# Two mixtures of experts: slots given out in two lots, with row scatters and gathers placed between other steps

### What does this kernel compute?

```python
def _moe(x, ln_w, ln_b, router_w, expert_wv, expert_proj):        # layer 1, E = 4
    h = _layernorm(x, ln_w, ln_b)
    expert_idx = jnp.argmax(h @ router_w, axis=-1)
    for e in range(E):
        gate_raw, value = jnp.split(h @ expert_wv[e], 2, axis=-1)
        y = gate_raw * jax.nn.sigmoid(gate_raw) * value @ expert_proj[e]
        out = out + jnp.where((expert_idx == e)[..., None], y, 0.0)

def _L2_ffn_ref(x, centroids, W1, b1, W2, b2):                    # layer 2, E = 8
    gates = jax.nn.sigmoid(u @ centroids.T)
    topk_vals, topk_idx = jax.lax.top_k(gates, 2)
    mask = jnp.zeros_like(gates).at[jnp.arange(n)[:, None], topk_idx].set(topk_vals)
    gates = mask / jnp.sum(mask, axis=-1, keepdims=True)
    h = gelu(jnp.einsum('nd,edf->enf', u, W1) + b1[:, None, :])
    out = jnp.einsum('ne,end->nd', gates, jnp.einsum('enf,efd->end', h, W2) + b2[:, None, :])
```

### Which lines change?

The slots are given out in two lots: tiles 0 to 11 (rounds 0 to 2) while the last dense round runs, tiles 12 to 15 after it. The counting on PE is now one small matmul per tile and matrix, accumulated in PSUM, in place of two wide ones and a prefix sum on DVE. The second lot continues the experts' blocks of the first and opens new blocks behind them. The scatters of the first lot are placed between the steps of POOL's last dense round; the gathers of tiles 4 to 15 are placed between the steps of POOL's first round of the next stage; only the gathers of tiles 0 to 3 stand ahead of it. SP issues the first four expert weight loads once the first lot's table is there, ahead of the sorted tiles, and loads these in groups of four tiles into two buffers while the experts run. Clearing the `vbd3` blocks now comes ahead of m2's gathers. The buffers move so that these things have room.

```diff
+PART_TILES = [slice(0, TILES - TPG), slice(TILES - TPG, TILES)]
+EXPERTS, PICKS = {"m1": E1, "m2": E2}, {"m1": 1, "m2": 2}
...
+        y_l1 = region_c[:, 2048:4096].rearrange("p (t d) -> p t d", t=TILES)
...
-        slots_in = region_b[:, 0:SLOT_TILES2 * D].rearrange("p (t d) -> p t d", t=SLOT_TILES2)
-        slotsT = [region_b[:, 5120 + 128 * i:5248 + 128 * i] for i in range(RING)]
-        slot_y = [region_b[:, 5632 + 128 * i:5760 + 128 * i] for i in range(RING)]
-        gated = [region_b[:, 6144 + 512 * i:6656 + 512 * i] for i in range(AHEAD)]
+        slots_in = region_b[:, 0:1024].rearrange("p (t d) -> p t d", t=2 * TPG)
+        slotsT = [region_b[:, 1024 + 128 * i:1152 + 128 * i] for i in range(RING)]
...
-            def route(name, E, hot):
-
-                b = R_.claim(pe, 0, (name, "count"), "dve")
+            def route(name, part):
+                E, own = EXPERTS[name], PART_TILES[part]
+                hot = counted[name][:, own, :]
+                n = own.stop - own.start
+                b = R_.claim(pe, *part_key(name, part, "count"), "dve")
                 made = sig(name + "_hot", 0)
-                pe.wait_ge(made.sem, GROUPS * HALVES)
-                mm(b[:, 0:TILES * E], C["ones"], hot)
-                R_.fill(0, (name, "count"), mm(b[:, 256:256 + TILES * E], C["before"], hot))
-                b = R_.claim(pe, 0, (name, "table"), "dve")
-                pe.wait_ge(sig(name + "_table", 1).sem, 1)
-                R_.fill(0, (name, "table"), tr(b[0:32, 0:P], small[:, 0, 0:32]))
+                pe.wait_ge(made.sem, own.stop // T2)
+                for t in range(n):
+                    mm(b[:, 0:E], C["ones"], hot[:, t, :], t == 0, t == n - 1)
+                rank = b[:, 64:64 + n * E].rearrange("p (t e) -> p t e", t=n)
+                mm(rank, C["before"], hot, True, False)
+                for u in range(1, n):
+                    ins = mm(rank[:, u:, :], C["ones"], hot[:, :n - u, :], False, u == n - 1)
+                R_.fill(*part_key(name, part, "count"), ins)
+                yield
+                b = R_.claim(pe, *part_key(name, part, "table"), "dve")
+                pe.wait_ge(sig(name + "_table", 1).sem, part + 1)
+                R_.fill(*part_key(name, part, "table"), tr(b[0:1, 0:P], route_s[:, 20, 0:1]))
+                yield
 
...
+            def rounds(program, name):
+                for g in range(GROUPS):
+                    streams = [program(g, s, HALF[s]) for s in range(HALVES)]
+                    take_turns(*streams, *([route(name, 0)] if name and g == GROUPS - 1 else []))
+                if name:
+                    take_turns(route(name, 1))
+
+            rounds(program_d1, "m1")
             experts("m1", SLOT_TILES1, (("gate", "act"), ("val", "dve")))
-            for g in range(GROUPS):
-                take_turns(*(program_d2(g, s, HALF[s]) for s in range(HALVES)))
-            route("r2", E2, route_w[:, 5, :])
+            rounds(program_d2, "m2")
             experts("m2", SLOT_TILES2, (("up", "act"),))
-            for g in range(GROUPS):
-                take_turns(*(program_d3(g, s, HALF[s]) for s in range(HALVES)))
+            rounds(program_d3, None)
 
...
-            def route(own, name, E, picks, slots, table):
...
+            def route(own, name, part):
+                E, tiles = EXPERTS[name], PART_TILES[part]
+                n = tiles.stop - tiles.start
+                ranks, late, masked = (route_w[:, i, 0:n * E].rearrange("p (t e) -> p t e", t=n) for i in range(3))
+                sums = [route_s[:, i, 0:2 * E] for i in (0, 1)]
+                seen, blocks, shift, moved, more, ends, nb = (route_s[:, i, 0:E] for i in (2, 3, 4, 5, 6, 7, 8))
+                room, below = route_s[:, 9, 0:E], route_s[:, 10, 0:E]
+                table, begun, new, upto = route_s[:, 20, 0:1], route_s[:, 21, 0:1], route_s[:, 22, 0:1], route_s[:, 23, 0:1]
+
+                if part == 0:
+                    own.did(V.memset(route_s[:, 0:11, :], 0.0))
+                    own.did(V.memset(route_s[:, 20:24, :], 0.0))
+                b = R_.take(dve, *part_key(name, part, "count"))
+                own.sync()
+                own.did(V.tensor_tensor(more, b[:, 0:E], seen, ALU.add))
+                own.sync()
+                own.did(V.tensor_scalar(nb, more, 1.0 / P, 0.5 - 0.5 / P, ALU.mult, ALU.add))
+                own.sync()
+                own.did(V.tensor_scalar(nb, nb, MAGIC, None, ALU.add))
+                own.sync()
+                own.did(V.tensor_scalar(nb, nb, MAGIC, None, ALU.subtract))
+                own.sync()
+                own.did(V.tensor_tensor(sums[0][:, E:], nb, blocks, ALU.subtract))
+                own.did(V.tensor_scalar(room, blocks, float(P), None, ALU.mult))
                 own.sync()
                 k, step = 0, 1
+                while step < E:
+                    own.did(V.tensor_tensor(sums[1 - k][:, E:], sums[k][:, E:], sums[k][:, E - step:2 * E - step], ALU.add))
                     own.sync()
                     k, step = 1 - k, 2 * step
+                own.did(V.tensor_scalar(ends, sums[k][:, E:], begun, None, ALU.add))
+                own.sync()
+                own.did(V.tensor_scalar(below, ends, C["row"], None, ALU.is_le))
+                own.did(V.tensor_tensor(moved, ends, nb, ALU.subtract))
+                own.did(V.tensor_scalar(new, C["row"], begun, None, ALU.is_ge))
+                own.sync()
+                own.did(V.tensor_reduce(upto, below, AX, ALU.add))
+                own.did(V.tensor_scalar(moved, moved, float(P), None, ALU.mult))
+                own.sync()
+                own.did(V.tensor_scalar(upto, upto, float(E - 1), float(P), ALU.min, ALU.mult))
+                own.sync()
+                own.did(V.tensor_tensor(upto, upto, table, ALU.subtract))
+                own.sync()
+                own.did(V.scalar_tensor_tensor(table, upto, new, table, ALU.mult, ALU.add), sig(name + "_table", 1))
+
+                R_.done(own, *part_key(name, part, "count"), V.tensor_tensor(
+                    ranks, b[:, 64:64 + n * E].rearrange("p (t e) -> p t e", t=n), bc(seen.unsqueeze(1), [P, n, E]), ALU.add))
+                own.sync()
+
+                def per_expert(v):
+                    return bc(v.unsqueeze(1), [P, n, E])
+
+                if part == 0:
+                    own.did(V.tensor_tensor(ranks, ranks, per_expert(moved), ALU.add))
+                else:
+                    own.did(V.tensor_tensor(late, ranks, per_expert(room), ALU.is_ge))
+                    own.did(V.tensor_tensor(moved, moved, shift, ALU.subtract))
                     own.sync()
+                    own.did(V.tensor_tensor(late, late, per_expert(moved), ALU.mult))
+                    own.did(V.tensor_tensor(ranks, ranks, per_expert(shift), ALU.add))
                     own.sync()
+                    own.did(V.tensor_tensor(ranks, ranks, late, ALU.add))
+                own.sync()
+                for i, (pick, slot) in enumerate(zip(hots[name], slots_of[name])):
+                    own.did(V.tensor_tensor(masked, ranks, pick[:, tiles, :], ALU.mult))
                     own.sync()
+                    own.did(V.tensor_reduce(route_s[:, 12 + i, 0:n], masked, AX, ALU.add))
+                    own.sync()
+                    own.did(V.tensor_copy(slot[:, tiles], route_s[:, 12 + i, 0:n]), sig(name + "_slots", 0))
+                if part == 0:
+                    own.did(V.tensor_copy(shift, moved))
+                    own.did(V.tensor_copy(seen, more))
+                    own.did(V.tensor_copy(blocks, nb))
+                    own.did(V.tensor_copy(begun, ends[:, E - 1:E]))
+                    own.sync()
+                yield
+                if name == "m2" and part == 1:
+                    for i in range(2):
+                        shares = route_w[:, 0:2, :].rearrange("p a n -> p (a n)")[:, 0:TILES * E2].rearrange("p (t e) -> p t e", e=E2)
+                        own.did(V.tensor_tensor(shares, hot2[i][:, :, :], gates2[:, :, :], ALU.mult))
+                        own.sync()
+                        own.did(V.tensor_reduce(gate_of[i][:, :], shares, AX, ALU.add))
+                        own.sync()
+                b = R_.take(dve, *part_key(name, part, "table"))
+                R_.done(own, *part_key(name, part, "table"), V.tensor_copy(experts_of[part], b[0:1, 0:64]))
+                yield
 
...
+            def scatter(name, part, lead, pace):
+
+                yield from pause(lead)
+                picks = PICKS[name]
+                rows = [rows_of(slot) for slot in slots_of[name]]
+                pool.wait_ge(sig(name + "_slots", 0).sem, picks * (part + 1))
+                n = 0
+                for t in range(TILES)[PART_TILES[part]]:
+                    for row in rows:
                         G.indirect_dma_start(sorted_dram, row[t], xn_keep[:, t, :], None).then_inc(scattered(), 16)
+                        n += 1
+                        if n % pace == 0:
```

(143 more changed lines are left out.)

59 lines of the change are left out of this document (11 added, 48 removed).

### What did one profiled run look like?

One profiled execution on the slowest core, in us unless ns is written; L12 is line 12 of the kernel. 1 busy time (PEld: TensorE's weight loads), 2 busy tenths in 40 slices (PEclk: granted clock), 3 DMA queues, 4 the chain that ended last, 5 costly groups with the idle time before them and its releaser, 6 DMA issues.

```text
span 1687.7 us, 26756 instructions
## 1 busy us (share of the span) xinstructions
PE 1080.1 (64%) x10165; PEld 866.3 (51%) x10165; DVE 956.6 (57%) x2607; ACT 531.7 (32%) x1141; POOL 434.8 (26%) x571
## 2 busy tenths in 40 slices
PE   4637247677686775392444048609989899898562
PEld 2526125465564654392343037607767577676452
DVE  6585885656666565033666201119779697796611
ACT  2535344444354433131111025401412514224121
POOL 2020201223223123204111510176134051341213
PEclk7655567879797777696666569959999899898676
DMA  9000100000000000581000168610000000002053
GB/s 290 13 13 13 19 1 8 1 1 8 1 8 1 2 8 4 169 266 33 7 7 7 36 198 249 184 44 2 8 1 2 7 2 8 1 1 101 16 134 76
DMA packets 66286, 82.20 MB, mean 49 GB/s; under 512 B 17704, under 2 KB 53232, under 8 KB 65904
## 3 DMA queue, kind: packets, MB, share of 16 engines
q1 hardware_dynamic: 62064, 72.09, 14.0%
q0 software_dynamic: 4096, 8.40, 1.7%
HBM read 65.13 MB, written 15.34 MB: 48 GB/s over the span
## 4 chain that ended last, share of the span: by engine, by line
PE 46%; DVE 24%; POOL 10%; ACT 7%; DMA 6%; issue 6%; SPq 1%; DVEq 0%; POOLq 0%; ACTq 0%
PE psum L477 38%; PE psum L481 8%; DMA region_a<-e_dram 4%; POOL region_a L2322 3%; POOL sorted_dram L2314 3%; DVE stats L1371 3%; DVE soft L1757 2%; POOL rstd L2207 2%; ACT mT L1064 2%; DVE mx L1760 1%; DVE mv L1375 1%; ACT L1054 1%; SPq L2359 1%; DVE region_b L1970 1%; DVE xn L1381 1%
## 5 line engine op out<-in xcount | busy, mean ns | idle before, releaser
L477 PE MATMUL psum<-xnT,wd 128*128 128x256 f32 x608 | 167.0, 427 | 4.4 <-DVE soft L1757 4.4
L481 PE MATMUL psum<-consts,xn 128*128 128x128 f32 x128 | 39.1, 406 | 200.2 <-DVE xn L1381 199.7
L2205 POOL TENSOR_TENSOR veps<-mv,eps 128x2 f32<-128x2 f32 (+1 forms) x92 | 19.4, 211 | 523.8 <-DVE mv L1375 523.0
L1054 ACT ACTIVATE soft<-soft 128x512 f32<-128x512 f32 (+1 forms) x146 | 88.8, 608 | 197.6 <-POOL soft L2253 173.6
L2253 POOL TENSOR_TENSOR soft<-soft,mx 128x512 f32<-128x512 f32 x96 | 100.3, 1044 | 192.5 <-DVE mx L1760 192.5
L477 PEld LDWEIGHTS psum<-xnT,wd 128*128 128x128 f32 x608 | 124.5, 214 | 26.8 <-DVE soft L1757 7.6
L481 PEld LDWEIGHTS psum<-consts,xn 128*128 128x128 f32 x128 | 21.9, 171 | 216.4 <-issue 205.4
L1058 ACT ACTIVATE probsT<-psum 128x512 f32<-128x512 f32 (+1 forms) x170 | 90.1, 559 | 91.9 <-PE psum L481 82.2
L481 PE MATMUL psum<-consts,soft 128*128 128x128 f32 (+1 forms) x568 | 92.7, 290 | 40.4 <-DVE soft L1576 15.0
L477 PE MATMUL psum<-region_b,region_a 128*128 128x128 f32 (+1 forms) x680 | 90.8, 292 | 27.2 <-DMA region_a<-e_dram 26.7
L477 PE MATMUL psum<-mT,t_b 128*64 128x256 f32 (+1 forms) x960 | 98.0, 346 | 15.0 <-ACT t_b L1080 14.9
(11 more groups left out here) (373 smaller groups left out, 2439.5 us busy)
## 6 DMA issues: line engine op xcount, KB each, us to landing
region_a<-e_dram SPq DMA_DIRECT2D x39, 514.0 KB, 4.8
region_a<-e_dram SPq DMA_DIRECT2D x19, 768.0 KB, 4.5
wd<-wd_dram SPq DMA_DIRECT2D x1, 4454.0 KB, 24.1
region_b<-e_dram SPq DMA_DIRECT2D x1, 4096.0 KB, 13.3
ctxT<-ctxT_dram SPq DMA_DIRECT2D x15, 256.0 KB, 2.7
y_sorted_dram<-region_b SPq DMA_DIRECT2D x58, 64.0 KB, 4.4
region_b<-sorted_dram SPq DMA_DIRECT2D x13, 256.0 KB, 4.9
sorted_dram<-hpad SPq DMA_DIRECT2D x1, 3072.0 KB, 13.1
```

The lines of the kernel that those rows point to most:

```text
L477: return nc.tensor.matmul(o, l, r, start=start, stop=stop)
L481: return nc.tensor.transpose(o, i, ident[0:n, 0:n])
L1054: own.did(nc.scalar.activation(o, i, f, **k), sig_)
```

### How fast was the old version?

| what | before |
| --- | --- |
| median of 3 runs | 1685.15 us (1684.39 to 1689.62) |
| profiled execution, its own time | 1689.46 us |
| its span | 1687.7 us |
| mean granted TensorE clock | 0.777 of full speed |
| PE busy | 1080.1 us (64%) |
| DVE busy | 956.6 us (57%) |
| ACT busy | 531.7 us (32%) |
| POOL busy | 434.8 us (26%) |

### Faster or slower?

Faster: a run takes 3.6% less time than it did.

The changed kernel takes 1625.57 us (median of 4 runs, 1623.38 to 1633.04) against 1687.38 us before (4 runs, 1684.39 to 1690.06). The ratio is 0.9642, with a 95% interval of 0.9613 to 0.9670: 62 us less.

A forecast was written before the change was run, and what follows sets the result against it. Bound: POOL's row transfers, issued one by one while PE, DVE and ACT are idle. Savings of 105 us less 47 us added give 58 us net, 1685 to about 1627 us; range 1602 to 1655 us.

The forecast's parts named there:

- POOL's transfers are serial at 1.27 us each, and 36 scatters leave the line: Layer 1's in-line scatters shrink from 16 to 4, saving 15 us; layer 2's from 32 to 8, saving 30 us.
- 36 gathers leave the line, less the wait for the landing, and the clearing of `vbd3` moves ahead: Ahead of the next dense stages: gathers save 13 and 28 us after the landing wait; clearing blocks earlier gives 3.5 us.
- The head of the expert loops: Between last scatter and first expert matmul, most of 10 and 13 us goes, about 8 us each, partly paid back in loop.
- The first lot's counting: In each last dense round, 24 small matmuls and some DVE work, partly overlapped, add 13 us; 26 us in all.
- The second lot's counting: After the last dense round, counting with 8 matmuls in place of 2 adds 3 us twice.
- Transfers between the steps stand ahead of normalisations and delay them: In the dense rounds, 24 scatters and 12 or 24 transfers sit ahead of some normalisations, adding 15 us together.
- The way to the other side: In affected rounds, 72 moved transfers return as 91 us, plus 42 us of counting: 1713 us; chance of slower 0.03.

### Why was the prediction right?

The prediction was 1627 us with a range of 1602 to 1655; the kernel took 1625.57 us against 1687.38 us before. The main cause of the outcome is that POOL's row transfers left the line in which the other engines stand idle. With the gathers alone put back in line the kernel took 1660.6 us, 35 us more. With every part put back and only the counting in two lots left it took 1704.5 us, 79 us more; less the 35 us of the gathers and the 6 us of the early weights (1631.6 us without them) that leaves 38 us for the scatters. The counting of the first lots takes back some 26 us: it stands at the start of the last dense rounds of layers 1 and 2, and DVE and PE stand in it.

Point by point, each step of the prediction with its size in bold, and then what the two profiled executions and the runs showed (d1, d2 and d3 are the dense stages of layers 1 to 3, each in four rounds):

- **POOL's transfers are serial at 1.27 us each, and 36 scatters leave the line (45 us).** Right. From PE's last count to the last scatter the trace after has 12.3 in place of 26.2 us in layer 1 and 20.2 in place of 49.8 us in layer 2: 43.5 us, the dearer second routing included. What the prediction didn't see is why it is robust: with the first lot's scatters behind the last round, not between its steps, the kernel took 1631.8 us, only 6 us more (4 us by the traces), since POOL has nothing else to do from its last reciprocal root of the round on. What counts is that the slots are known early.
- **36 gathers leave the line, less the wait for the landing, and the clearing of `vbd3` moves ahead (44.5 us).** Right in kind and 3 us too high: 12.2 + 29.2 = 41.4 us from first gather to first transpose.
- **The head of the expert loops: weights already there, only two groups of sorted tiles ahead (8 us each).** Too high: from last scatter to first gather 4.7 and 6.0 us, 11 us in all. The first expert matmul did come 5.9 and 9.0 us earlier, but the loops gave back 1.3 and 3.0 us: PE's waits for weights behind the first expert matmul rose from 0.3 to 2.4 us and from 10.9 to 13.5 us. It is not the early weights that do this, since with them put back behind the sorted tiles the loops stayed as long (60.9 and 99.5 us from first expert matmul to first gather, against 60.8 and 99.1 us; 59.6 and 96.1 us before). That the later groups of sorted tiles are now loaded among the weights fits, but no run shows it alone.
- **The first lot's counting (13 us in each last round).** Right: 13.0 and 12.9 us, and by the stated mechanism. PE needed 10.4 us for 48 instructions; DVE stood 8.2 and 7.1 us for it and then routed for 4.4 and 5.5 us, before it made the `xn` (the normalised rows) of the round. Of these 14.8 and 15.9 us only 2 to 3 us overlap with what passed between the two rounds before. With 14 counting matmuls in place of 24 (and 6 in place of 8 for the second lot) the kernel took 1615.9 us, 10 us less, which shows that this work is in the line.
- **The second lot's counting (3 us in each layer).** Too high: the stretches that hold it and the scatters shrank by 43.5 us, 2.1 us less than the 45.6 us of the scatters that left (36 at 1.266 us), so it costs 2.1 us and not 6.
- **Transfers between the steps stand ahead of normalisations and delay them (15 us together).** Twice too high: 5.7 us in the last d2 round, 0.9 us in the last d1 round, 2.2 us in the first d3 round, and nothing in d2's first round; 7.3 us with the 1.5 us that d2's first three rounds gained taken off. The place where it shows most is the last d2 round, in the timeline of the changed kernel (`mv` is mean and variance, `rstd` the reciprocal root that POOL makes of it):

```profile
905.97 1.03 POOL L2379 DMA_INDIRECT sorted_dram<-region_a,mlw  x1 [0.17 <-issue]
...
909.91 0.25 DVE L1405 BATCH_NORM_AGGREGATE mv<-stats 128x2 f32<-128x6 f32 x2
...
914.88 0.96 POOL L2379 DMA_INDIRECT sorted_dram<-region_a,mlw  x1 [0.30 <-issue]
...
915.87 0.20 POOL L2266 TENSOR_TENSOR veps<-mv,eps 128x2 f32<-128x2 f32 x1
...
916.15 0.72 POOL L2268 TENSOR_TENSOR rstd<-veps,neghalf 128x2 f32<-128x2 f32 x1
...
916.90 0.60 DVE L1411 TENSOR_SCALAR region_a<-xg,mv,rstd 128x128 f32<-128x128 f32 x2 [5.43 <-POOL rstd L2268]
```

  DVE had the first `mv` of the third normalisation at 910.2, but POOL comes to its root only behind eight scatters, at 915.87, and DVE stands 5.43 us for it. It is POOL's order and not the traffic of the early weight loads: with these loads behind the round it is as long (56.2 us from the last matmuls of round 2 to those of the last round, against 56.1 us), and with the scatters behind the round and the loads left in it 51.0 us. In the last d1 round little of the kind happens (0.9 us): POOL is through with the first lot long before its last root of the round, at 671.41, and then stands 12.70 us for the second lot's slots:

```profile
671.41 1.01 POOL L2268 TENSOR_TENSOR rstd<-veps,neghalf 128x2 f32<-128x2 f32 x1
...
685.11 1.03 POOL L2379 DMA_INDIRECT sorted_dram<-region_a,mlw  x1 [12.70 <-DVE mlw L2111]
...
688.97 0.96 POOL L2379 DMA_INDIRECT sorted_dram<-region_a,mlw  x1 [0.30 <-issue]
```

The two terms that were too high on the gain side (5 us at the expert loops, 3 us at the gathers) and the two too high on the cost side (8 us of delays, 4 us of second counting) nearly cancel, so the sum came out closer than its terms; that part is luck. The way to the other side that the prediction named, 1713 us (all 72 moved transfers come back inside the rounds as 91 us, the counting costs 42 us), did not come about in its first half: the counting does block PE and DVE, but of the 91 us only about 7 came back, since the dense rounds have room for POOL's transfers.

The Trainium skill, in "DMA: Bandwidth & Descriptors", section "SWDGE vs HWDGE vs iDMA", says that for a transfer issued from GpSimd a software program on that engine computes the descriptors. This trace fits it as far as it can show: each of the 48 scatters and 48 gathers occupies POOL for 0.94 to 1.3 us, whatever the other engines do, so moving one does not make it cheaper; what POOL does in that time it does not show.

### What carries over to other kernels?

Where an engine issues row transfers one by one while the others stand still, look first at when their indices can be known, and give them out in lots as soon as the data of a lot is there; an engine with idle time in the stage before then absorbs the transfers almost wherever they are placed. Price what the lots add as work in the line: here it stood at a stage boundary, where the engines wait for each other and TensorE's granted clock was 0.50. Matmuls of 4 to 96 columns cost there by their number and not by their width, so fold one sum into another: with 14 counting matmuls in place of 24 for the first lot the kernel took 1615.9 us in place of 1625.6 us.

### What did the runs show of the hardware that was not expected?

- TensorE's granted clock stayed at 0.50 (1.2 GHz) while 48 counting instructions ran back to back for 10.4 us, in both last rounds (windows 561.7 to 577.5 and 874 to 892 us, PE busy 10.7 of 15.8 and 11.9 of 18 us). With 28 such instructions it was 0.50 as well:

```profile
561.00:572.50 11.50, 6.45 (x30) 6.41 (x30) 6.63 (x42) 0.00 (x0) 2.59 (x5) 0.50 0.01 1
...
870.00:883.50 13.50, 7.45 (x35) 7.10 (x34) 9.02 (x47) 0.00 (x0) 2.76 (x5) 0.50 0.00 0
```

- These instructions, two for each matmul, came 0.216 us apart with 4 to 48 columns (48 in 10.37 us), 0.217 us apart with 8 to 96 columns (48 in 10.41 us) and 0.218 us apart when 28 of them took 6.11 us: width made next to no difference.
- A scatter issued while PE, DVE and ACT are busy costs POOL as much as one in an idle machine: medians of 958 and 962 ns over the 48 scatters of the changed kernel and of the kernel before. With 24 scatters and four weight loads the DMA traffic in the last d2 round rose from 7 to 104 GB/s. The 5.7 us by which that stretch grew go with the scatters and not with the traffic: with the weight loads taken out of the round it had 49 GB/s and was as long, with the scatters taken out and the loads left in it had 86 GB/s and was 5 us shorter.
